# Attention and binary layer on eight cores: two constant products taken out, the calls in another sequence

### Which function is being tuned?

```python
def reference(x, Wq, bq, Wk, bk, Wv, bv, Wo, bo, weight, bias):   # x 4 x 1024 x 512
    n = layernorm(x)
    q, k, v = n @ Wq.T + bq, n @ Wk.T + bk, n @ Wv.T + bv         # 16 heads of 32
    q, k = rope(q), rope(k)                                       # one angle for all heads of a token
    att = softmax(einsum('bshd,bstd->bsht', q, k) / sqrt(32))     # the heads of one token among themselves
    out = swapaxes(einsum('bsht,bstd->bshd', att, v), 1, 2).reshape(B, S, E)
    x = x + out @ Wo.T + bo
    bw = where(weight >= 0, 1, -1) * mean(abs(weight), axis=1)
    return x + einsum('bsi,oi->bso', layernorm(x), bw) + bias
```

### What was edited?

Two constant products (`keep_warm(2)`) behind the second transposes are taken out. On every engine calls trade places. On TensorE the queries of tile 0 mix with those of tile 1, the transposes of tile 2 go behind the values of tile 0, and the scores of tile 0 go ahead of the keys of tile 2, while the scores of tile 1 stay behind the transposes of tile 3. The loads of the two halves of the value weights are swapped, and the value bias comes ahead of the last x. No operation besides the two products is added, taken out or resized.

```diff
--- before.py
+++ after.py
@@ -185,10 +185,10 @@
             load_x(2)
             weight("q", wq, 2)
             weight("q", wq, 3)
+            weight("v", wv, 1)
             weight("v", wv, 0)
-            weight("v", wv, 1)
+            sp.dma_start(bv_row[:], bv.partition_broadcast(P)).then_inc(bv_ld, 16)
             load_x(3)
-            sp.dma_start(bv_row[:], bv.partition_broadcast(P)).then_inc(bv_ld, 16)
             move_values(0)
             move_values(1)
             move_values(2)
@@ -323,56 +323,56 @@
             x_as_is_rest()
             split_hi("q", 0)
             xT_high(0)
+            split_hi("k", 1)
+            split_hi("k", 2)
             xT_high(1)
-            split_hi("k", 1)
             split_hi("q", 1)
-            split_hi("k", 2)
             split_hi("k", 3)
             split_hi("q", 2)
             split_hi("q", 3)
             scale_keys()
             split_hi("v", 0)
-            normal1(2)
             load_out_weights()
             split_hi("v", 1)
             scale_queries()
             load_signs()
+            normal1(2)
+            load_res(3)
             keys_diagonal(0)
-            load_res(1)
             load_res(0)
             xT_high(2)
+            load_res(2)
+            split_hi("o", 0)
             load_row(fb_row, fb, fb_ld)
-            load_res(3)
-            split_hi("o", 0)
-            load_res(2)
+            keys_diagonal(1)
             normal1(3)
-            keys_diagonal(1)
-            magnitudes()
-            xT_high(3)
             exponent(0)
             split_hi("o", 1)
+            xT_high(3)
+            magnitudes()
             exponent(1)
             keys_diagonal(2)
             probs_diagonal(0)
+            probs_diagonal(1)
             oT_high(0)
-            probs_diagonal(1)
             exponent(2)
             keys_diagonal(3)
+            load_row(bo_row, bo, bo_ld)
             round_sum()
+            load_res(1)
             oT_high(1)
-            load_row(bo_row, bo, bo_ld)
             probs_diagonal(2)
             exponent(3)
             oT_high(2)
             probs_diagonal(3)
             centre2(0)
+            centre2(1)
             oT_high(3)
-            centre2(1)
             yT_high(0)
             centre2(2)
             yT_high(1)
+            yT_high(2)
             alpha()
-            yT_high(2)
             yT_high(3)
 
         @block.gpsimd
@@ -447,35 +447,35 @@
 
             pool.memset(minus_half[:], -0.5).then_inc(half_done, 1)
             identity()
+            rstd1(0, shift=False)
             zeros(pool, p_diag[0], p_zeroed[0])
-            rstd1(0, shift=False)
-            zeros(pool, k_diag[0], k_zeroed[0])
             rstd1(1, shift=False)
             rstd1(2)
+            zeros(pool, k_diag[0], k_zeroed[0])
             key_bias(0)
             zeros(pool, k_diag[1], k_zeroed[1])
             query_bias(0)
+            key_bias(1)
             rstd1(3)
-            key_bias(1)
             query_bias(1)
             key_bias(2)
             abs_sum()
+            query_bias(2)
             abs_sum_rest()
-            query_bias(2)
             key_bias(3)
             query_bias(3)
             residual(0)
             sum_rest()
             residual(1)
             residual(2)
+            residual(3)
             add_fb(0)
-            residual(3)
             add_fb(1)
+            add_fb(2)
             rstd2(0)
+            add_fb(3)
             rstd2(1)
-            add_fb(2)
             rstd2(2)
-            add_fb(3)
             rstd2(3)
             finish(pool, 0)
             finish(pool, 1)
@@ -634,71 +634,71 @@
             dve.memset(two_over_e[:], 2.0 / E).then_inc(set_done, 1)
             zeros(dve, p_diag[1], p_zeroed[1])
             deviations0()
+            x_as_is()
             split_lo(dve, "k", 0)
-            x_as_is()
             stats1(1)
             normal1(1)
             xT_low(0)
+            split_lo(dve, "k", 1)
             split_lo(dve, "q", 0)
-            split_lo(dve, "k", 1)
+            split_lo(dve, "k", 2)
+            xT_low(1)
             split_lo(dve, "q", 1)
-            xT_low(1)
-            split_lo(dve, "k", 2)
+            stats1(2)
+            keys_T(0)
+            split_lo(dve, "k", 3)
             split_lo(dve, "q", 2)
-            stats1(2)
             split_lo(dve, "q", 3)
-            split_lo(dve, "k", 3)
-            keys_T(0)
             split_lo(dve, "v", 0)
+            split_lo(dve, "v", 1)
             queries_T(0)
-            split_lo(dve, "v", 1)
             keys_T(1)
             stats1(3)
+            queries_T(1)
+            value_bias(0)
             xT_low(2)
-            queries_T(1)
+            maxima(0)
+            shifted(0)
             signs()
             keys_T(2)
-            value_bias(0)
-            maxima(0)
             maxima(1)
-            shifted(0)
             shifted(1)
             denominators(0)
+            denominators(1)
             value_bias(1)
             normalize(0)
+            queries_T(2)
             probs_T(0)
             xT_low(3)
-            queries_T(2)
-            denominators(1)
             normalize(1)
             value_bias(2)
+            probs_T(1)
+            split_lo(dve, "o", 0)
+            maxima(2)
             keys_T(3)
-            split_lo(dve, "o", 0)
-            probs_T(1)
-            maxima(2)
+            shifted(2)
+            denominators(2)
+            queries_T(3)
+            normalize(2)
             oT_low(0)
-            shifted(2)
-            queries_T(3)
-            denominators(2)
+            probs_T(2)
             split_lo(dve, "o", 1)
-            normalize(2)
-            probs_T(2)
             value_bias(3)
+            maxima(3)
             oT_low(1)
-            maxima(3)
             shifted(3)
+            first_sum(0)
             denominators(3)
             normalize(3)
-            first_sum(0)
             probs_T(3)
             oT_low(2)
             stats2(0)
             first_sum(1)
+            stats2(1)
             first_sum(2)
-            stats2(1)
             oT_low(3)
+            yT_low(0)
             stats2(2)
-            yT_low(0)
             first_sum(3)
             yT_low(1)
             stats2(3)
@@ -873,28 +873,27 @@
             as_is(q_ps[0], "q", 0)
             as_is(q_ps[0], "q", 1)
             x_T(1)
-            keep_warm(2)
             as_is(k_ps[0], "k", 1)
             as_is(k_ps[0], "k", 2)
             as_is(k_ps[0], "k", 3, k_mm)
             hi_hi(k_ps[1], 1, "k", ALL, True)
             lo_hi(k_ps[1], 1, "k", ALL)
-            hi_hi(q_ps[1], 1, "q", ALL, True)
             hi_hi(q_ps[0], 0, "q", BACK)
             lo_hi(q_ps[0], 0, "q", BACK)
-            hi_lo(q_ps[0], 0, "q", BACK, q_mm)
+            hi_hi(q_ps[1], 1, "q", ALL, True)
             lo_hi(q_ps[1], 1, "q", ALL)
             hi_lo(k_ps[1], 1, "k", ALL, k_mm)
-            x_T(2)
+            hi_lo(q_ps[0], 0, "q", BACK, q_mm)
             hi_lo(q_ps[1], 1, "q", ALL, q_mm)
             pe.wait_ge(k_turned, 1)
             value(0)
+            x_T(2)
             pe.wait_ge(q_turned, 1)
             value(1)
+            scores(0)
             pe.wait_ge(k_turned, 2)
             key(2)
             x_T(3)
-            scores(0)
             scores(1)
             pe.wait_ge(q_turned, 2)
             query(2)
```

### What does the profiler show before the change?

One profiled execution on the slowest core, in us unless ns is written; L12 is line 12 of the kernel. 1 busy time (PEld: TensorE's weight loads), 2 busy tenths in 40 slices (PEclk: granted clock), 3 DMA queues, 4 the chain that ended last, 5 costly groups with the idle time before them and its releaser, 6 DMA issues.

```text
span 77.2 us, 1500 instructions; the slowest of 8 cores (76.7 to 77.2 us)
## 1 busy us (share of the span) xinstructions
PE 71.6 (93%) x546; PEld 55.9 (72%) x546; DVE 60.4 (78%) x113; ACT 47.2 (61%) x73; POOL 44.7 (58%) x42
## 2 busy tenths in 40 slices
PE   4997999899999999999999999999999999999900
PEld 4992374588888878878868886886886888888900
DVE  3895649897881796899989979996994994896750
ACT  5141567689583999369990999896379374323000
POOL 6639300057999832995165607007999993639720
PEclk9999999999999999999999999999999999999996
DMA  0769989999799779807509280051800000000554
GB/s 10 262 103 329 318 245 331 341 325 123 323 361 290 231 114 208 310 6 129 155 6 172 100 135 1 8 202 70 133 2 0 8 0 0 0 0 4 210 188 145
DMA packets 13015, 11.38 MB, mean 147 GB/s; under 512 B 8912, under 2 KB 9168, under 8 KB 12752
## 3 DMA queue, kind: packets, MB, share of 16 engines
q1 hardware_dynamic: 11856, 7.62, 35.2%
q10 hardware_dynamic: 1152, 3.67, 16.6%
HBM read 9.19 MB, written 2.10 MB: 146 GB/s over the span
## 4 chain that ended last, share of the span: by engine, by line
PE 75%; DMA 11%; SPq 7%; DVE 1%; issue 1%; ACT 1%
PE b L720 34%; PE b L724 18%; DMA stage_q<-in_wq 11%; PE o_ps L827 5%; PE s_ps L812 5%; PE b L846 5%; PE b L842 5%; SPq L157 4%; PE t_ps L780 4%; SPq L160 2%; ACT wq_hi L226 1%; DVE b L631 1%; SPq L181 1%; DVE stage_v L147 1%; PE b L865 0%
## 5 line engine op out<-in xcount | busy, mean ns | idle before, releaser
L280 ACT ACTIVATE p_diag<-probT 32x512 f32<-32x512 f32 x16 | 10.1, 630 | 2.4 <-DVE probT L617 2.2
L397 POOL TENSOR_TENSOR kT<-k_raw,small 128x512 f32<-128x512 f32 x4 | 8.1, 2025 | 4.8 <-DVE k_raw L565 4.8
L280 ACT ACTIVATE k_diag<-kT 32x512 f32<-32x512 f32 x16 | 10.0, 628 | 0.9 <-POOL kT L397 0.8
L397 POOL TENSOR_TENSOR qT<-q_raw,small 128x512 f32<-128x512 f32 x4 | 6.3, 1586 | 5.2 <-DVE q_raw L557 5.2
L383 POOL TENSOR_TENSOR stat<-stat,minus_half 128x1 f32<-128x1 f32 x4 | 2.9, 732 | 9.6 <-DVE stat L497 7.7
L720 PE MATMUL b<-wo_hi,oT 128*128 128x512 f32 x32 | 8.3, 402 | 0.0
L720 PE MATMUL b<-wv_hi,xT 128*128 128x512 f32 x32 | 8.1, 395 | 0.0
L434 POOL TENSOR_TENSOR x_res<-x_res,bo_row 128x512 f32<-128x512 f32 x4 | 5.1, 1285 | 4.8 <-DMA bo_row<-in_bo 4.8
L720 PE MATMUL b<-wq_hi,xT 128*128 128x512 f32 x28 | 7.5, 406 | 0.2 <-ACT wq_hi L226 0.2
L720 PEld LDWEIGHTS b<-wv_hi,xT 128*128 128x128 f32 x32 | 6.0, 188 | 1.5
L720 PEld LDWEIGHTS b<-wo_hi,oT 128*128 128x128 f32 x32 | 5.8, 188 | 1.7 <-issue 0.6
(11 more groups left out here) (92 smaller groups left out, 167.9 us busy)
## 6 DMA issues: line engine op xcount, KB each, us to landing
x_in<-in_x SPq DMA_DIRECT2D x4, 256.0 KB, 6.4
stage_k<-in_wk SPq DMA_DIRECT2D x4, 256.0 KB, 6.9
stage_q<-in_wq SPq DMA_DIRECT2D x4, 256.0 KB, 6.8
stage_v<-in_wv SPq DMA_DIRECT2D x2, 512.0 KB, 9.5
stage_k<-in_wo ACTq DMA_DIRECT2D x1, 1024.0 KB, 6.0
stage_q<-in_wf ACTq DMA_DIRECT2D x1, 1024.0 KB, 8.5
x_res<-in_res ACTq DMA_DIRECT2D x4, 256.0 KB, 7.5
v_mem<-v_b SPq DMA_DIRECT2D x4, 256.0 KB, 3.1
```

What stands on the lines that cost most here:

```text
L280: last = act.activation(dst[t % 2][quad, r * E:(r + 1) * E], src[quad, :], ACT.Copy)
L397: return pool.tensor_tensor(dst[:].rearrange("p (n h) -> p n h", h=H), src[:].rearrange("p (h n) -> p n h", h=H), small[:, at].unsqueeze(1 ...
```

### How fast was the old version?

| | us |
|---|---|
| time, three runs | 79.94, 87.22, 87.30 (median 87.22) |
| the profiled execution, its own time | 79.02 |
| its span, from the first to the last instruction, slowest core | 77.2 |
| spans of the eight cores | 76.7 to 77.2 |
| TensorE matmuls busy | 71.6 (93%) |
| VectorE / ScalarE / GpSimd busy | 60.4 / 47.2 / 44.7 |
| mean granted TensorE clock, eight cores | 0.991 to 1.000 |

### Did it help?

New time over old: 1.0125, so slower.

The changed kernel took 80.84 us in the median of four runs (80.70 to 80.88, and 88.0), against 83.58 us in the median of four of before (79.53, 79.94, 87.22 and 87.30). In the longer ones some cores ran at a lower granted clock (0.83 on two cores in the one of 88.0 us), so ratios are taken from the others, and times and core spans from here on are of runs and cores at a mean granted clock over 0.98 where nothing else is said. The ratio is 1.0125, 95% interval 1.0080 to 1.0169. The change costs about 1.0 us. The forecast ratio was 79.8 / 79.5 = 1.004.

The account below looks back on a forecast made before the run. TensorE was taken to bound the kernel from 15.33 to 73.52 us, after a gate by the last query-weight quarter. Constants gain 0.0 us, apart scores cost 0.33 us: 79.5 + 0.33 = 79.8 us, range 78.9 to 81.1.

Parts of the forecast that it names:

- The term that held: Scores of tiles 0 and 1 on TensorE: apart 2.40 us, together 2.07 us, so +0.33 us.
- The step that failed: TensorE from 15.33 us: same products in another sequence, the only readable price being narrow products, +0.33 us.
- thin slack at 31 us and behind: Tightest new places, the low parts ahead of attend(1) and out_project(0), were to keep some 0.5 us.
- The two products of constants: At about 10.0 to 10.5 us: removing 0.44 us together gains the path 0.0 us.
- the wait for the rounded query weights: TensorE's wait ending at 15.33 us was to grow from 0.2 to some 0.65 us.
- the biased queries of tile 0: Ready near 23.4 us, about a microsecond later; scores of tile 0 at about 26.5 us don't wait.

### Why the forecast missed the size

The change costs 1.0 us of 79.7: 1.25% (0.80 to 1.69%) in the measurement that the forecast was for. The forecast was 0.3 us. The direction and one of the two terms held; a second term was missing. The main cause of what was missed is a collision: VectorE's last low part of the query weights runs into GpSimd's key bias and takes 2.1 instead of 0.7 us, on the cores where the bias begins first, and such a core is done 0.8 to 0.9 us later.

**The term that held.** The forecast said that scores of tiles 0 and 1 apart, and not in one group, cost 0.33 us, from 1.01 us for a lone group of narrow products and 0.19 us more for the wide products behind it. The kernel before with that edit alone showed just these rows (1.01, 2.07, 1.01, 2.06 us). It took 79.82 us, 0.76% (0.42 to 1.09%) above before: four cores paid 0.3 us and four 0.5 to 0.7 us, since the other engines still followed the old sequence. In the changed kernel with only the keys of tile 0 turned behind VectorE's low parts again, all eight cores paid 0.33 us between the first product of rounded query weights and the end (58.41 against 58.08 us).

**The step that failed.** "From 15.33 us the same products run in another sequence. The one price that I can read is that of narrow products." The sequence of the other engines ahead of those products had a price too, which the forecast put at nothing. VectorE now turns the keys of tile 0 ahead of the last three low parts of the weights; on the late core of the changed kernel's profile it waits 1.0 us for ScalarE to scale these keys, and the low parts then stand where GpSimd adds the key bias. When the bias begins first, the low part beside it takes 2.1 instead of 0.7 us, and TensorE waits 0.5 us for it. The stretch from the first rounded query product to the end took 59.2 to 59.3 us on each such core, 0.8 to 0.9 us more than on the cores without a wait there. The closest pair, in one execution: with the low part 0.03 us ahead of the bias it took 0.69 us and the stretch 58.38 us; with the low part 0.13 us behind, 2.10 and 59.22 us. I looked for thin slack at 31 us and behind, where VectorE is busiest, and named waits ahead of the second attention and the first output product. No core of the trace shows a wait there.

**Why one core's cost became the kernel's.** Which of the two begins first hangs on two things: when the last query quarter lands, which sets the low parts, and when GpSimd is done with the memset that now stands ahead of the bias. In three profiles of the changed kernel, the collision held up 5 of the 20 cores at a granted clock over 0.98, all five with that quarter's rounding begun at 15.2 us or later; none of those that began earlier was. That time isn't a limit: one more core (granted clock 0.832) had the collision with the rounding begun at 14.9 us, and with the loads put back one with 14.5 us, since their biases began early as well. A late core is already the likely slowest of eight, and the collision adds 0.8 to 0.9 us to just that one. Of core spans, 19% stood 0.6 us or more above the median, against 6% before and 5% with the keys turned behind the low parts. That edit alone took the kernel to 79.55 us (ratio 1.0044), and in a second measurement to 79.81 us, beside 80.33 us for the changed kernel. The times of that last pair don't separate with certainty (ratios 1.0063 and 1.0058, with overlapping intervals); what is shown is the mechanism, in durations. So the price is 0.33 us for every core and, for the time of the slowest, some 0.5 us by the medians of that pair (0.3 us without the longest run). In the first profile the two terms cover the whole: without the 0.8 to 0.9 us the late core's span of 79.2 us would be 78.3 to 78.4 us, still the longest, and the time about 80.0 us, which is 0.3 us over the 79.7 us of before. That is an estimate from one execution. How large the collision's share is on average isn't settled: the changed kernel's ratio itself came out as 1.0125 in one measurement and 1.0063 in another. GpSimd's memset put back to its old place was not tried either.

The Trainium skill, "SBUF — State Buffer", section "Who interferes with whom", says that a VectorE instruction with two SBUF inputs contends with a GpSimd instruction that reads SBUF, not with one that only writes it. It calls the ports that they share an exclusive lock, and says that issue order decides which of the two is blocked. The traces agree in all three points: the low part (two SBUF inputs) beside the bias took 2.11 us and ended 0.56 us after it; the first value part beside GpSimd's memset took 1.21 us, no longer than the one behind it; and where VectorE began first, as on core 2 of the kernel before, it was GpSimd's key bias that took 2.46 us, against 1.60 us on core 0, where the bias began first. Core 0 of that same trace shows the collision itself (start us, us):

```profile
18.02 2.29 DVE L140 TENSOR_TENSOR wv_lo<-stage_v,wv_hi 128x1024 fp32r<-128x1024 f32 x1 [0.48 <-ACT wv_hi L226]
...
17.63 1.60 POOL L397 TENSOR_TENSOR kT<-k_raw,small 128x512 f32<-128x512 f32 x1 [0.63 <-DVE k_raw L565]
```

A value part begun behind the bias took 2.29 us, where the others took 1.18 us. So the collision could have been read in the trace of before.

**The two products of constants.** The forecast said that taking them out brings 0.0 us, since TensorE would meet the rounded query weights later anyway. The 0.0 held: without them alone the kernel took 79.20 to 79.55 us, and its median core span was 77.2 against 77.25 us. The reason was only half right: the wait for the rounded query weights didn't grow to 0.65 us, and with the constants out no core waited 0.2 us or more for them. TensorE is held sooner, at the keys of tile 1: on all eight cores these start 0.04 to 0.06 us after ScalarE has rounded the last key quarter, before and after. Those waits hardly appear in the list of waits (0.2 us on four cores with the constants out), because the products ahead of them count as busy till then.

**A reading that was wrong and did no harm.** The forecast had the biased queries of tile 0 ready near 23.4 us, "about a microsecond later" than before. Before they were ready at 23.52 us already (21.93 + 1.59 us), and in the changed kernel's profile at 24.0 to 25.4 us. The scores of tile 0 began at 26.5 us or later there and still didn't wait for them.

**What turned out not to matter.** The changed kernel's front was some 0.5 us later in its own profile. With ScalarE's sequence there put back the kernel took 79.86 us, and with the sequence of the loads put back 79.73 us, both no better than the 79.55 us with the keys turned behind the low parts and all the rest changed. In these three kernels the last key quarter was rounded by 13.2 to 13.4 us in the middle of the cores, against 13.5 us in that profile. Before had 13.0 us, but it had 13.3 us with only the constants out and 13.4 us with only the scores apart, so the gap lay in the loads of these two executions. ScalarE's front did matter in another way: with it put back, the last low part of the queries began 1.24 us ahead of the key bias on all eight cores, and the collision fell on the low parts of the values, at some 0.4 us on four of them.

### What carries over to other kernels?

Read each moved VectorE instruction against what GpSimd does at that moment: the second of two that collide waits for what is left of the first, and durations of one form that differ threefold in a trace mark the place. With eight cores, ask of a moved call what it does to the core whose data lands last, not to the typical one; a cost that strikes one core in four (5 of 20 here) strikes an execution of eight much more often. A call that waits for another engine should stand behind work that is ready, not ahead of it.

### What did the hardware show unexpectedly?

- In a collision the second to begin pays, and pays what is left of the first. A low part that began 0.14 us after GpSimd's bias took 2.11 us; one that began 0.03 us ahead of the bias took 0.69 us; and where the bias began beside a running value part in the kernel before, it took 2.46 us and the value part 1.18 us.
- Splitting a group of narrow products costs on both sides: 0.14 us in the group (1.01 against 0.87 us, the mean of a second group directly behind it), and 0.19 us in the wide products behind. The Trainium skill, "TensorEngine Tiling (Array Packing)", section "Key Properties", says that a change of tiling mode drains TensorE; the rows above agree that each change has a price, 0.33 us for each further pair.
- The rounding of the last query quarter began between 13.8 and 15.7 us on the cores of the profiles that share the changed sequence of loads, a spread wider than the whole effect of the change.
